# Global attention: inverses of the softmax sums as exponents of negative logarithms on ScalarE, and a new placing of the slots

### What does this kernel compute?

```python
h = frames(x) @ mdct                                    # (32, 626, 128)
# attention 1, 4 heads of 32 features
scores = einsum('bhcd,bhed->bhce', Q1, K1) / sqrt(32)
kth = top_k(scores, 5)[0][..., -1:]
local = merge(softmax(where(scores >= kth, scores, -inf)) @ V1) @ Wo1.T + bo1
# attention 2
glob = merge(softmax(Q2 @ K2.T / sqrt(32)) @ V2) @ Wo2.T + bo2
# residual, layer norms, expert: gelu(x @ fc1.T) @ fc2.T, next: gelu(y @ next_w.T + next_b)
```

### What was edited?

For attention 2, ScalarE no longer copies a chunk of `product` in one instruction: it copies the half with the products, and takes the natural logarithm of the half with the sums, from PSUM to `stage`. Later, in a slot of the new table `N_AT`, it takes the exponent of the negative logarithm in place. VectorE multiplies by it as before, and has its reciprocals only for attention 1. Two loads of a table set of ScalarE are written by hand: one ahead of the iterations, one after the GELUs of each iteration. All slot tables have new numbers: the same pieces of work stand in other slots, and in another order on each engine.

```diff
@@ slot tables (UNITS, S_AT, T_AT, M_AT, V_AT and JOBS are new in the same manner)
-    O_AT = (
-        (24, 36, 46),
-        (31, 41, 52),
-    )
+    O_AT = (
+        (22, 36, 44),
+        (31, 39, 52),
+    )
-    I_AT = (
-        (30, 32, 35, 38, 48),
-        (33, 37, 46, 46, 56),
-    )
+    N_AT = (24, 43, 47)
+
+    I_AT = (30, 36, 42, 45, 53)
     D_AT = (
-        (34, 39, 50),
-        (39, 48, 58),
+        (25, 44, 51),
+        (38, 48, 54),
     )
@@ ScalarE
-                act.copy(stage[:, plan.place_in(phase, chunk, 3, 2), :, 0:n_c], product[:, :, 0:n_c]).then_inc(product_free, 1)
+                here = stage[:, plan.place_in(phase, chunk, 3, 2), :, 0:n_c]
+                if phase == 1:
+                    act.copy(here, product[:, :, 0:n_c]).then_inc(product_free, 1)
+                else:
+                    act.copy(here[:, 0, :], product[:, 0, 0:n_c])
+                    act.activation(here[:, 1, :], product[:, 1, 0:n_c], ACT.Ln).then_inc(product_free, 1)
+
+            def inverse(it, back, chunk):
+
+                here = stage[:, plan.place_in(0, chunk, 3, 2), 1, 0:CHUNK[chunk][1]]
+                act.wait_ge(product_free, chunk_number(it, 0, chunk + 1, back))
+                act.activation(here, here, ACT.Exp, scale=-1.0).then_inc(inverse_found, 1)
@@ after the GELUs
+                    act.preload_act_table_set("natural_log_exp_and_others")
@@ VectorE
-            def divide(it, back, phase, chunk, s):
+            def invert(it, back, chunk, s):
+                n_c = CHUNK[chunk][1]
+                here = stage[:, plan.place_in(1, chunk, 3, 2), 1, :]
+                for n, (at, size) in enumerate(((0, P), (P, P)) if n_c > P else ((0, n_c),)):
+                    if plan.I_AT[2 * chunk + n] == s:
+                        dve.wait_ge(product_free, chunk_number(it, 1, chunk + 1, back))
+                        dve.reciprocal(here[:, at:at + size], here[:, at:at + size]).then_inc(pieces_found, 1)
+
+            def divide(it, back, phase, chunk):
...
-                for n, (at, size) in enumerate(pieces):
-                    if plan.I_AT[phase][first + n] == s:
-                        dve.wait_ge(product_free, chunk_number(it, phase, chunk + 1, back))
-                        dve.reciprocal(here[:, 1, at:at + size], here[:, 1, at:at + size]).then_inc(inverse_found, 1)
...
+                if a == 0:
+                    dve.wait_ge(pieces_found, batch(it, off, 5, (2, 4, 5)[chunk]))
+                else:
+                    dve.wait_ge(inverse_found, batch(it, off, 3, chunk + 1))
```

More of the change, by code:

```diff
@@ L82 @@
         X: {
[L83 to L88, removed]
+            4: [("next", -4, 1)],
+            7: [("turn_n", -3, 0)],
+            10: [("mix", -3, 0), ("turn_n", -3, 1)],
+            14: [("q2", -1, 0), ("v1", 0, 0)],
             15: [("k2", -1, 0)],
             16: [("up", -3, 0)],
[L91 to L101, removed]
+            19: [("q2", -1, 1)],
+            20: [("up", -3, 1)],
+            21: [("k2", -1, 1), ("rows2", -2, 1)],
+            23: [("mix", -3, 1)],
+            25: [("up", -3, 2)],
+            26: [("v1", 0, 1)],
+            29: [("up", -3, 3)],
+            30: [("up", -3, 4)],
+            31: [("up", -3, 5), ("up", -3, 6)],
+            34: [("up", -3, 7)],
+            38: [("rows1", 0, 0)],
+            39: [("turn", 1, 0)],
         },
@@ L104 @@
             3: [("turn", 1, 1)],
[L105 to L108, removed]
+            4: [("mdct", 2, 0)],
+            10: [("wo2", -2, 0)],
+            13: [("q1", 1, 0)],
+            14: [("q1", 1, 1)],
             16: [("wo2", -2, 1)],
[L110 to L115, removed]
+            17: [("rows1", 0, 1)],
+            20: [("k1", 1, 0), ("mdct", 2, 1)],
+            24: [("down", -3, 0), ("k1", 1, 1)],
+            29: [("down", -3, 1)],
+            31: [("next", -3, 0)],
+            32: [("v2", -1, 0), ("rows2", -1, 0)],
+            34: [("v2", -1, 1)],
         },
@@ L120 @@
     S_AT = (
-        (1, 3, 5, 7, 9, 13, 14, 15, 17, 19, 21, 23, 25, 25, 28, 30, 32, 34, 36, 38),
-        (0, 1, 3, 5, 6, 7, 8, 9, 11, 15, 19, 21, 22, 24, 24, 27, 30, 33, 37, 37),
+        (2, 5, 5, 6, 8, 10, 13, 15, 15, 19, 19, 21, 22, 22, 24, 27, 27, 30, 34, 34),
+        (1, 1, 1, 3, 3, 5, 8, 8, 14, 18, 18, 23, 23, 25, 27, 28, 29, 35, 35, 37),
     )
     T_AT = (
-        (5, 5, 7, 8, 8, 9, 10, 12, 16, 16, 21, 23, 24, 25, 25, 28, 29, 31, 31, 34, 35, 35, 36, 38, 39),
-        (2, 8, 8, 8, 11, 15, 16, 16, 20, 21, 22, 22, 24, 24, 25, 25, 28, 28, 31, 32, 34, 36, 37, 41, 42),
+        (4, 5, 5, 7, 7, 7, 9, 9, 14, 16, 16, 21, 23, 23, 24, 24, 25, 27, 28, 32, 36, 36, 36, 37, 37),
+        (4, 5, 5, 11, 12, 12, 13, 14, 17, 20, 22, 22, 24, 25, 25, 27, 29, 29, 32, 35, 38, 38, 42, 43, 44),
     )
-    M_AT = (9, 13, 16, 20, 22, 22, 27, 31, 34, 37, 38, 40, 42, 46, 48)
+    M_AT = (10, 12, 13, 23, 23, 23, 29, 29, 32, 36, 37, 40, 43, 46, 48)
     V_AT = (
-        (14, 15, 20, 22, 22, 26, 26, 33, 35, 35, 39, 39, 41, 41, 41),
-        (20, 21, 28, 29, 31, 33, 33, 40, 40, 43, 45, 46, 51, 51, 52),
+        (15, 21, 21, 21, 21, 24, 24, 34, 35, 35, 39, 39, 39, 39, 41),
+        (21, 24, 25, 29, 29, 31, 35, 38, 38, 41, 45, 45, 45, 50, 50),
     )
     O_AT = (
-        (24, 36, 46),
-        (31, 41, 52),
-    )
-    I_AT = (
-        (30, 32, 35, 38, 48),
-        (33, 37, 46, 46, 56),
-    )
+        (22, 36, 44),
+        (31, 39, 52),
+    )
+    N_AT = (24, 43, 47)
+    I_AT = (30, 36, 42, 45, 53)
     D_AT = (
-        (34, 39, 50),
-        (39, 48, 58),
+        (25, 44, 51),
+        (38, 48, 54),
     )
@@ L153 @@
         X: {
-            8: [("stats_h", 1, 0)],
+            6: [("stats_h", 1, 0)],
             13: [("limits2", -2, 1)],
             32: [("limits1", 0, 0)],
+            39: [("limits1", 0, 1)],
         },
         Y: {
[L159 to L162, removed]
+            3: [("gelus", -3, 0)],
+            19: [("stats_hh", -2, 0)],
+            28: [("limits2", -1, 0)],
+            29: [("stats_h2", -2, 0)],
         },
@@ L350, in build @@
         product_full, product_free = sem("product_full"), sem("product_free")
-        inverse_found = sem("inverse_found")
+        inverse_found, pieces_found = sem("inverse_found"), sem("pieces_found")
         divided = sem("divided")
@@ L775, in body @@
                                     copy_out(it, back, q, chunk)
+                                if q == 0 and plan.N_AT[chunk] == s:
+                                    inverse(it, back, chunk)
                             for i in range(TURNED):
@@ L868, in mask @@
                 dve.scalar_tensor_tensor(here, here, KEPT, here, ALU.is_ge, ALU.mult).then_inc(masked, 1)
-            def divide(it, back, phase, chunk, s):
+            def invert(it, back, chunk, s):
[6 more added lines that the diff above has]
+            def divide(it, back, phase, chunk):
                 a, off = plan.T_ATTN[phase], plan.T_OFF[phase] - back
                 lo_c, n_c = CHUNK[chunk]
-                here = stage[:, plan.place_in(phase, chunk, 3, 2), :, :]
-                pieces = ((0, P), (P, P)) if n_c > P else ((0, n_c),)
-                first = 2 * chunk
-                for n, (at, size) in enumerate(pieces):
-                    if plan.I_AT[phase][first + n] == s:
-                        dve.wait_ge(product_free, chunk_number(it, phase, chunk + 1, back))
-                        dve.reciprocal(here[:, 1, at:at + size], here[:, 1, at:at + size]).then_inc(inverse_found, 1)
[L881 to L885, removed]
+                here = stage[:, plan.place_in(phase, chunk, 3, 2), :, 0:n_c]
+                if a == 0:
+                    dve.wait_ge(pieces_found, batch(it, off, 5, (2, 4, 5)[chunk]))
+                else:
+                    dve.wait_ge(inverse_found, batch(it, off, 3, chunk + 1))
+                if chunk == 0 and (it.index + off >= 1):
+                    computed(dve, it, off - 1, ("v2", "wo2")[a], 1)
+                dve.tensor_tensor(attnT[a][:, lo_c:lo_c + n_c], here[:, 0, :], here[:, 1, :], ALU.mult).then_inc(divided, 1)
             def job(it, name, off, part):
@@ L925, in body @@
                             for chunk in range(3):
-                                divide(it, back, q, chunk, s)
+                                if q == 1:
+                                    invert(it, back, chunk, s)
+                                if plan.D_AT[q][chunk] == s:
+                                    divide(it, back, q, chunk)
                         for u in plan.slot_units(it, phase, slot):
```

### What did one profiled run look like?

How to read it: one execution, slowest core, us unless ns; L and a number is a source line. 1 busy time by engine, 2 the same in 40 slices (tenths; PEclk the granted TensorE clock), 3 DMA queues, 4 the chain that set the end, 5 groups by cost and what they waited for, 6 DMA issues and landing times.

```text
span 2830.7 us, 69575 instructions
## 1 busy us (share of the span) xinstructions
PE 2614.9 (92%) x26322; PEld 1895.5 (67%) x26322; DVE 2191.4 (77%) x3794; ACT 1698.9 (60%) x3390; POOL 1206.6 (43%) x2059
## 2 busy tenths in 40 slices
PE   4789999999999999999999999999999999999985
PEld 3556777766777776677777667777766777766653
DVE  2678888888888888888888888888888888887630
ACT  1345666656666665666666566666656666665543
POOL 3114334455533445553344555334455533443433
PEclk8889999999999999999999999999999999999977
DMA  2232333332233333323333332333332233222110
GB/s 71 65 77 62 93 97 80 78 87 79 71 98 97 79 79 87 79 71 98 97 79 79 86 79 72 98 97 79 80 85 79 73 98 97 75 77 73 42 44 31
DMA packets 123450, 224.01 MB, mean 79 GB/s; under 512 B 31120, under 2 KB 51152, under 8 KB 123088
## 3 DMA queue, kind: packets, MB, share of 16 engines
q1 hardware_dynamic: 123120, 219.58, 30.2%
HBM read 49.22 MB, written 31.23 MB: 28 GB/s over the span
## 4 chain that ended last, share of the span: by engine, by line
PE 68%; ACT 9%; POOL 8%; issue 6%; DVE 6%; SPq 2%; DMA 1%; POOLq 0%; DVEq 0%; ACTq 0%
PE ring L604 13%; PE product L624 12%; PE product L628 9%; PE scores L590 8%; PE ring L666 5%; PE scores L591 4%; PE ring L695 4%; POOL xf L977 3%; ACT prob L731 3%; PE ring L674 3%; PE ring L691 2%; SPq L504 2%; ACT gT L762 2%; POOL nrm L977 2%; PE ring L678 2%
## 5 line engine op out<-in xcount | busy, mean ns | idle before, releaser
L731 ACT ACTIVATE prob<-ring 128x512 f32<-128x512 f32 (+3 forms) x1600 | 872.9, 590 | 508.9 <-PE ring L604 452.4
L818 DVE MAX8 top<-scores 128x8 f32<-128x626 f32 (+1 forms) x640 | 496.5, 795 | 228.1 <-PE scores L591 227.6
L821 DVE TENSOR_REDUCE most<-scores 128x1 f32<-128x626 f32 (+1 forms) x640 | 495.3, 799 | 116.8 <-PE scores L591 115.8
L868 DVE SCALAR_TENSOR_TENSOR prob<-prob 128x1024 f32<-128x1024 f32 (+3 forms) x480 | 540.1, 1132 | 10.1 <-ACT prob L731 10.1
L624 PE MATMUL product<-prob,val 128*32 128x256 f32 (+1 forms) x7680 | 532.7, 349 | 6.8 <-DVE prob L868 3.2
L628 PE MATMUL product<-prob,ones 128*32 128x256 f32 (+1 forms) x7680 | 518.6, 341 | 0.0
L1037 POOL TENSOR_TENSOR gz<-gz,h_old 128x640 f32<-128x640 f32 x32 | 49.4, 1543 | 859.5 <-ACT gz L765 859.5
L880 DVE RECIPROCAL stage<-stage 128x128 f32<-128x128 f32 (+1 forms) x320 | 291.3, 920 | 74.7 <-ACT stage L741 74.7
L628 PEld LDWEIGHTS product<-prob,ones 128*32 128x32 f32 (+1 forms) x7680 | 243.6, 110 | 107.5 <-issue 1.1
L624 PEld LDWEIGHTS product<-prob,val 128*32 128x32 f32 (+1 forms) x7680 | 183.6, 109 | 183.5 <-issue 54.3
L910 DVE TENSOR_TENSOR lo<-full,hi 128x242 fp32r<-128x242 f32 (+1 forms) x256 | 189.5, 750 | 115.2 <-ACT full L754 103.7
(11 more groups left out here) (141 smaller groups left out, 5334.9 us busy)
## 6 DMA issues: line engine op xcount, KB each, us to landing
spill<-hx SPq DMA_DIRECT2D x32, 640.0 KB, 6.2
hxp<-spill SPq DMA_DIRECT2D x32, 640.0 KB, 5.0
stack1a<-hi SPq DMA_DIRECT2D x256, 78.2 KB, 2.1
stack1b<-hi SPq DMA_DIRECT2D x256, 78.2 KB, 2.1
stack2a<-hi SPq DMA_DIRECT2D x256, 78.2 KB, 2.1
stack2b<-hi SPq DMA_DIRECT2D x256, 78.2 KB, 2.1
expert<-experts SPq DMA_DIRECT2D x32, 514.5 KB, 3.6
h_old<-h SPq DMA_DIRECT2D x32, 320.0 KB, 3.5
```

Of the source, the lines that this page charges most:

```text
L731: act.activation(prob[0:m, plan.place_in(phase, b, BLOCKS, RING), heads[0]:heads[-1] + 1, 0:n_c], ring[0:m, n % BANKS, 0:len(heads) * n_c] ...
L818: dve.max(top[0:m, k, :], src).then_inc(scores_free, 1)
L821: dve.tensor_reduce(most[0:m, k:k + 1], src, AX.X, ALU.max, negate=True).then_inc(scores_free, 1)
L868: dve.scalar_tensor_tensor(here, here, KEPT, here, ALU.is_ge, ALU.mult).then_inc(masked, 1)
```

### How long did it take before?

| | value |
|---|---|
| median of three runs | 2842.52 us (2839.23 to 2850.93) |
| the profiled execution's own time | 2832.94 us |
| its span | 2830.7 us |
| TensorE busy | 2614.9 us, 92% |
| VectorE busy | 2191.4 us, 77% |
| ScalarE busy | 1698.9 us, 60% |
| GpSimd busy | 1206.6 us, 43% |
| mean granted clock | 0.973 |

### What happened to the run time?

New time over old: 0.9876, so faster.

The kernel took 2806.93 us (2803.85 to 2814.21), against 2841.43 us for the kernel before in the same comparison: a ratio of 0.9876, with a 95% interval from 0.9845 to 0.9907. The profiled execution took 2803.85 us, its span is 2801.8 us.

A forecast was written before the change was run, and what follows sets the result against it. The prediction took TensorE to bound the repeated part, with only idle time to win: 2842.5 us, less 24 us of waits for maxima, plus 7 us for the longer-held product bank, gives 2826 us, range 2800 to 2850 us.

The forecast's parts named there:

- TensorE's own work stays, and only its idle time can be won: TensorE, 600 to 2200 us: busy 1543.43 of 1600 us, its work unchanged by the change, only 56.6 us idle to win from.
- The lighter VectorE frees 24 us: Score matmuls on TensorE waiting for VectorE's maxima: about half of 48 us true cost over the whole kernel should go.
- the 58 us of waits for maxima: TensorE, 600 to 2200 us: score matmuls held for buffers whose maximum is not taken; 44.6 us are partly hidden weight loads.
- The inverses cost ScalarE 70 us and the kernel 7 us: ScalarE, attention 2: some 0.7 us more for each of 96 chunks; product bank held 0.3 us longer, a quarter charged.
- The other side, ScalarE's release of the bank delaying the ring, at 2880 us: ScalarE's bank release and inverses precede exponents the ring awaits: 0.3 to 0.5 us a chunk; chance of slower 0.19.

### Why was the prediction right in its range and wrong in its reasons?

The forecast was 2826 us with a range from 2800 to 2850 us, and faster; measured were 2806.93 us. The gain of 34.5 us is twice the 16 us that were forecast, and came from a place that the forecast had ruled out. That the time lies in the range is luck.

**The main cause.** The new order shortens TensorE's own work. The new slots let the blocks of 32-column matmuls (the products with the values and the sums) stand together more: TensorE goes over to them 15 times in a batch and not 19 times. With only this number taken from 19 to 15 in the old tables, by moving five blocks by one to two slots and with all of VectorE's reciprocals kept, the kernel took 2804.48 us, a ratio of 0.9892 [0.9874, 0.991], where the change had 0.9876 [0.9845, 0.9907]. TensorE's busy time a batch fell from 79.70 to 78.65 us in that run, and from 79.70 to 79.00 us in the change. From 400 to 2400 us the changed kernel's clock stood at its lower level for 44.4 us, and the same matmuls take nearly twice as long there. With half of that time taken off, its busy time at full clock would be some 78.1 us a batch, an estimate. With four changes put back into the new order the kernel took 2914.73 us, mostly by new pauses and their lower clock, and the same estimate gives 78.6 us. So of the 1.6 us that the new order saves in a batch at full clock, the fewer changes account for 0.55 us (in the new order) to 1.05 us (in the old one). The rest comes from other differences of the order, which were not taken apart. The Trainium skill, TensorEngine Tiling (Array Packing), "Key Properties", says "Changing tiling mode (not just tile) drains the TensorE"; the runs agree that a change costs time, 0.14 to 0.26 us each, but none shows that a drain is what costs it.

**TensorE's own work stays, and only its idle time can be won.** This step failed, and it is the one that matters most. The matmuls were the same 26322, but their busy time was not fixed: it fell from 2614.9 to 2585.6 us, while the idle time from 600 to 2200 us stayed at 56.7 us. The forecast read a busy engine as work that the order can't shorten.

**The lighter VectorE frees 24 us.** This step failed too. With the reciprocals of attention 2 left out of the old kernel and nothing added, the ratio was 0.9998 [0.9985, 1.0011]: the 58 us of waits for maxima were worth nothing there. In the new kernel such waits grew to 78 us with the time falling.

**The inverses cost ScalarE 70 us and the kernel 7 us.** The mechanism was right, and the size nearly. Copy, logarithm and exponent are busy 32.1, 33.9 and 36.7 us in all and replace 49.2 us of copies: 53.5 us more, 0.56 us a chunk for the 0.7 us that were put. For 256 columns they took 0.37, 0.39 and 0.41 us where 0.3, 0.47 and 0.47 us were put, and the product bank is held 0.17 us longer and not 0.3 us. Nine more loads of ScalarE's table set, 11.6 us, were not in the sum; all of ScalarE's work together is 56.4 us more. In the old slots, ScalarE's inverses with their table loads gave a ratio of 1.0034 and no inverses 0.9998, a cost of about 10 us; in the new slots, 0.9876 and 0.9873, nothing that can be told. The Trainium skill, ScalarE: Activation LUTs, "What ACT_TABLE_LOAD costs", gives 186 ns and 0.833 ns an element for an activation with immediate scale and bias, an estimate of 399 ns for 256 elements; the trace agrees with 389 and 408 ns.

**The other side, ScalarE's release of the bank delaying the ring, at 2880 us,** did not happen. The danger lay in the new order itself: with the new slots but with all reciprocals on VectorE the kernel took 2868.42 us, 1.0117 of before. There a reciprocal and a mask of 0.94 and 1.16 us stand ahead of the maximum that frees a scores buffer, TensorE pauses 1.5 us in most batches, and the mean clock from 400 to 2400 us is 0.97. Taking the reciprocals to ScalarE is what makes this order usable: against the new slots with the five reciprocals where they were put, it is worth 2.4%, and in the old order nothing. Other slots for the reciprocals were not tried.

**What the change gives back.** In the old order the batches take 82.6 us each and the granted clock is 1.00; with 15 changes there a batch takes 81.46 us. In the changed kernel it takes 81.90 us at a mean clock of 0.99, in spite of the same 15 changes: pauses of TensorE, among them some that end in a late transfer or a maximum, are followed by a lower clock, which costs an estimated 0.9 us a batch. On the other hand its last six batches with the emptying take 426.3 us and not 445.0 us, and 442.1 us in the old order with 15 changes. The new order shortens this end, then, with and without inverses (426.7 us with none, worked out as the other ends). In these 18.7 us TensorE is idle 5.7 us less and at the lower clock 13.7 us less (60.2 us for 73.9 us), half of which is 6.9 us; the other 6 us are shorter work at full clock, an estimate. By which of the slots the end is shorter was not tried, and stays open. So the two kernels reach almost the same time in part by different ways: that the blocks' standing together is enough for a gain of this size is shown in the old order, and for the changed kernel it is part of the account.

### What carries over to other kernels?

Where one engine is busy 96% of the time, look at what its instructions cost in their present neighbourhood before looking for waits: the same matmuls may take less if those that use part of the columns stand together. Look at the granted clock too before comparing busy times, since a lower clock hides such a gain. Moving work off an engine with slack brings nothing by itself, but may be what a better order needs; try the order and the move apart and together. A wait counted in the profile, even of the bounding engine's weight loads, is no gain until a run without it shows one.

### What did the runs show of the hardware?

Going over to matmuls of 32 weight columns and back costs TensorE 0.14 to 0.26 us beyond the matmuls, as busy time and not as idle time: 0.26 us between 15 and 19 changes in a batch and 0.16 us between 19 and 23 in the old order, and an estimated 0.14 us between 15 and 19 in the new one. Between 19 and 23 the batch itself was no longer.

TensorE's granted clock fell behind single short pauses in otherwise full work. In the changed kernel TensorE pauses for 2.73 us ahead of a transfer's landing. The clock is full before the pause and in it, then stands at 0.50, the level of 1.2 GHz, and is back at 1.00, the level of 2.4 GHz, at 1421 us:

```profile
1406.00:1410.00 4.00, 4.00 (x54) 3.03 (x44) 3.72 (x5) 2.74 (x6) 3.41 (x8) 1.00 0.51 119
1410.00:1413.00 3.00, 0.82 (x10) 0.27 (x2) 3.00 (x4) 0.00 (x0) 2.17 (x6) 1.00 0.67 185
1416.00:1420.00 4.00, 4.00 (x44) 1.77 (x36) 0.61 (x2) 0.00 (x0) 3.41 (x8) 0.50 0.00 0
1421.00:1425.00 4.00, 4.00 (x65) 3.78 (x67) 3.65 (x6) 3.17 (x8) 1.28 (x1) 1.00 0.00 0
```

The pause itself, on TensorE, and the same eight matmuls ahead of it and behind it, 0.61 us and 1.08 us:

```profile
1409.73 0.61 PE L629 MATMUL product<-prob,ones 128*32 128x256 f32 x8
...
1413.55 1.78 PE L605 MATMUL ring<-stack1a 104*128 104x114 f32 x8 [2.73 <-DMA stack1a<-limit_row]
...
1416.12 1.08 PE L629 MATMUL product<-prob,ones 128*32 128x256 f32 x8
```

From 400 to 2400 us no kernel of the old order has a pause of TensorE over 1.0 us, and the clock is 1.00 throughout. Not every pause is followed by a fall: behind the one of 1.50 us that is shown for the new order with VectorE's reciprocals the clock stays full.

```profile
1363.00:1367.00 4.00, 3.56 (x54) 2.64 (x58) 4.00 (x6) 1.00 (x2) 2.90 (x8) 1.00 0.11 40
```

The loads of ScalarE's table set stood in the profile with 1283 ns each, 71 of them after and 62 before (91.2 and 79.6 us). What they cost in time was not measured apart: in the new slots the kernels with and without the inverses and the added loads take the same time, and in the old slots the two together cost about 10 us.
